# Attention scores of the second query chunk as three rounded passes of split queries and keys

**Profiler page.** The page is one execution under the profiler, slowest core; times in us unless marked ns, Lnnn a source line. Parts: engine busy times, 40 slices in busy tenths (PEclk is TensorE's granted clock), DMA queues, the critical chain, the costliest instruction groups (busy, mean ns, idle before and its releaser), DMA issues. The chain is left out here.

```text
span 1156.4 us, 26607 instructions
## 1 busy us (share of the span) xinstructions
PE 1096.4 (95%) x10046; PEld 937.3 (81%) x10046; DVE 829.5 (72%) x2423; ACT 627.9 (54%) x1607; POOL 209.7 (18%) x246
## 2 busy tenths in 40 slices
PE   6999999999999998999999999977989999998898
PEld 4899899889988998788888888855757777777687
DVE  5777467646764775866777675789987988898454
ACT  5644444444544443554344443456868877786552
POOL 0422132222223221441000000031022012210110
PEclk9999999999999999999999999978889999998899
DMA  9200000000000000301000000020110000000323
GB/s 308 73 25 2 1 2 1 1 1 1 1 1 1 1 1 1 101 1 30 1 1 1 1 2 1 14 77 1 33 34 31 4 34 33 33 2 3 103 70 105
DMA packets 26702, 32.92 MB, mean 28 GB/s; under 512 B 4960, under 2 KB 21968, under 8 KB 26576
## 3 DMA queue, kind: packets, MB, share of 16 engines
q1 hardware_dynamic: 26576, 31.22, 8.8%
HBM read 29.04 MB, written 2.17 MB: 27 GB/s over the span
## 5 line engine op out<-in xcount | busy, mean ns | idle before, releaser
L333 DVE TENSOR_TENSOR a_ps<-a_ps,causal 128x256 f32<-128x256 f32 x128 | 54.7, 427 | 93.4 <-PE a_ps L642 93.4
L1547 PE MATMUL b_ps<-ln_high,b_high 128*128 128x512 f32 x256 | 101.2, 395 | 1.1 <-ACT gate_up_raw L1462 1.1
L692 PE MATMUL a_ps<-a_wo_high,a_oT 128*128 128x256 f32 x512 | 101.2, 282 | 0.1
L1547 PE MATMUL b_ps<-ln_low,b_high 128*128 128x512 f32 x256 | 100.6, 393 | 0.0
L1547 PE MATMUL b_ps<-ln_high,b_low 128*128 128x512 f32 x256 | 100.4, 392 | 0.0
L316 POOL TENSOR_TENSOR a_probs<-a_probs,a_inv 128x256 f32<-128x256 f32 x64 | 40.2, 627 | 331.4 <-DVE a_inv L353 331.4
L1581 PE MATMUL b_ps<-b_wd_high,b_mid 128*128 128x256 f32 x512 | 96.4, 283 | 0.0
L508 ACT CAST a_oT<-a_ps 128x512 fp32r<-128x512 f32 x64 | 37.5, 587 | 106.9 <-PE a_ps L670 106.9
L494 ACT ACTIVATE a_probs<-a_ps,a_negmax 128x128 f32<-128x128 f32 x128 | 47.1, 368 | 89.4 <-DVE a_negmax L339 76.6
L1462 ACT ACTIVATE gate_up_raw<-b_ps 128x512 f32<-128x512 f32 x64 | 37.5, 598 | 95.6 <-PE b_ps L1547 95.5
L1347 DVE TENSOR_TENSOR gate_up_raw<-gate_up_raw,b_ps 128x512 f32<-128x512 f32 x64 | 42.9, 685 | 61.8 <-ACT gate_up_raw L1462 33.9
(11 more groups left out here) (436 smaller groups left out, 3000.7 us busy)
## 6 DMA issues: line engine op xcount, KB each, us to landing
gate_up_raw<-a_scratch SPq DMA_DIRECT2D x8, 768.0 KB, 3.8
gate_up_raw<-in_D_main SPq DMA_DIRECT2D x8, 304.5 KB
x<-in_hidden SPq DMA_DIRECT2D x4, 512.0 KB, 11.2
a_raw<-in_A_q SPq DMA_DIRECT2D x4, 512.0 KB, 8.3
gate_up_raw<-in_A_o SPq DMA_DIRECT2D x1, 2048.0 KB, 13.9
gate_up_raw<-in_B_g SPq DMA_DIRECT2D x1, 2048.0 KB, 12.1
gate_up_raw<-in_B_u SPq DMA_DIRECT2D x1, 2048.0 KB, 9.7
out<-x SPq DMA_DIRECT2D x8, 256.0 KB, 2.7
```

The costliest lines, as they stand in the source:

```text
L333: nc.vector.tensor_tensor(diagonals, diagonals, r.causal[:].rearrange("p (o k) -> p o k", o=1).to_broadcast([P, 2, P]), ALU.add).then_inc( ...
L692: mm = nc.tensor.matmul(ps[:, out_bank(job), 0:HID], opart, wpart, start=(k == 0 and j == 0), stop=(k == QUARTER - 1 and j == len(passes) ...
L1547: mm = nc.tensor.matmul(ps[:, bank, :], wpart, xpart, start=(j == 0), stop=(j == len(passes) - 1))
```

**Old kernel.**

| | before |
|---|---|
| median of 3 runs | 1168.89 us (1160.69 to 1169.45) |
| the profiled execution | 1158.39 us, span 1156.4 us |
| TensorE matmuls | busy 1096.4 us, 95% of the span |
| TensorE weight loads | 937.3 us, 81% |
| VectorE | 829.5 us, 72% |
| ScalarE | 627.9 us, 54% |
| GpSimd | 209.7 us, 18% |
| scores, 256 columns (L642) | from 18.8 to 443.9 us; VectorE's mask (L333) waited 93.4 us in all for them, in 55 waits |

**Reference program.**

```python
q = (hidden_states @ Wq.T).reshape(b, s, NH, HD).transpose(0, 2, 1, 3)
k = (hidden_states @ Wk.T).reshape(b, s, NKV, HD).transpose(0, 2, 1, 3)
v = (hidden_states @ Wv.T).reshape(b, s, NKV, HD).transpose(0, 2, 1, 3)
...
scores = jnp.einsum('bhqd,bhkd->bhqk', qf, kf)
causal = jnp.tril(jnp.ones((s, s), dtype=bool))[None, None]
neg = jnp.finfo(scores.dtype).min
scores = jnp.where(causal, scores, neg)
attn = jax.nn.softmax(scores, axis=-1).astype(v.dtype)
out = jnp.einsum('bhqk,bhkd->bhqd', attn, v_rep)
out = out.transpose(0, 2, 1, 3).reshape(b, s, NH * HD)
return out @ Wo.T + bo
```

**Patch.** The 256-column matmul of each batch and head becomes three passes over rounded parts. For that ScalarE writes a rounded copy of the projected keys (all 512 columns) and of the queries' second chunks, and besides a float32 copy of the first chunks of both; VectorE then subtracts the rounded copy from the accumulator to get the low parts (`k_rests`, `q_rests`). The queries have one buffer in place of two. The new operands need room: half of the low keys and the query parts lie where the second half of the first expert weights (`gate_up_raw`, index 0) is loaded, so that load of 1 MB is cut off from the early one and waits for the last scores. Code that only declares semaphores or addresses is left out below.

```diff
@@ -204,10 +210,24 @@
         wo = next_weights.raw[:, 1].rearrange("p e c f -> p (e c f)").rearrange("p (h n) -> p h n", n=HID)
         bo = sb("bo", [P, 1, HID])
         later = kept.xnT[:].rearrange("p c t -> p (c t)")
-        kT = later[:, 0:NKV * GROUP].rearrange("p (g t) -> p g t", t=GROUP)
-        qT = later[:, NKV * GROUP:(NKV + 2) * GROUP].rearrange("p (s t) -> p s t", t=GROUP)
+        FIRSTS = GROUP_BATCHES * P
+        def rounded(name, shape, offset):
+            return nc.alloc_sbuf_tensor_at("a_" + name, [P] + shape, F32R, offset=offset)
+        k_high = rounded("k_high", [NKV, GROUP], kept.xnT_at)
+        k_first = later[:, NKV * GROUP:NKV * (GROUP + FIRSTS)].rearrange("p (g b t) -> p g b t", g=NKV, t=P)
+        late_at, k_low_size = next_weights.late_at, NKV // 2 * GROUP
+        k_low_homes = [rounded(f"k_low{x}", [NKV // 2, GROUP], at) for x, at in enumerate((r.first_xnT_at, late_at))]
+        q_high, q_low = [rounded(name, [GROUP_BATCHES, P], late_at + (k_low_size + x * FIRSTS) * WORD)
+                         for x, name in enumerate(("q_high", "q_low"))]
+        q_first = next_weights.late_half().rearrange("p e c f -> p (e c f)")[
+            :, k_low_size + 2 * FIRSTS:k_low_size + 3 * FIRSTS].rearrange("p (b t) -> p b t", t=P)
         v_rest = later[:, (NKV + 2) * GROUP:(NKV + 4) * GROUP].rearrange("p (t n) -> p t n", n=NKV * HD)
+        def k_low(g):
+            return k_low_homes[g // 2][:, g % 2, :]
         v_first = ahead.xn[:].rearrange("p t d -> p (t d)").rearrange("p (t n) -> p t n", n=NKV * HD)
         v = [half[:, t, :] for half in (v_first, v_rest) for t in range(GROUP_TILES // 2)]
         negmax = sb("negmax", [P, 2, GROUP_TILES])
@@ -289,12 +309,14 @@
                 sp.dma_start(wo, w_o.rearrange("(h p) n -> p h n", p=P)).then_inc(wo_loaded, 16)
                 sp.dma_start(bo[:, 0, :], b_o.rearrange("(a n) -> a n", a=1).to_broadcast([P, HID])
                              ).then_inc(bo_loaded, 16)
-                next_weights.load(sp, 0)
+                next_weights.load_early(sp)
                 for g in range(GROUPS):
                     sp.wait_ge(r.x_loaded[g], 16)
                 sp.wait_ge(wo_split, SPLITS)
                 next_weights.load(sp, 1)
                 next_weights.load_router(sp)
+                sp.wait_ge(scores_ready, 2 * GROUPS * NH)
+                next_weights.load_late(sp)
             @block.gpsimd
             def _(pool):
@@ -339,6 +361,16 @@
                     nc.vector.tensor_reduce(negmax[:, s, 2 * b + 1:2 * b + 2], ps[:, SC[b], P:QW],
                                             AX_X, ALU.max, negate=True).then_inc(max_ready, 1)
+                def k_rests(i, g):
+                    dve.wait_ge(k_rounded, i * NKV + g + 1)
+                    nc.vector.tensor_tensor(k_low(g), ps[:, PROJ[0], :], k_high[:, g, :].bitcast(F32),
+                                            ALU.subtract).then_inc(k_taken, 1)
+                def q_rests(G):
+                    dve.wait_ge(q_rounded, G + 1)
+                    seconds = ps[:, PROJ[1], :].rearrange("p (b k t) -> p b k t", k=2, t=P)[:, :, 1, :]
+                    nc.vector.tensor_tensor(q_low[:], seconds, q_high[:].bitcast(F32), ALU.subtract).then_inc(q_taken, 1)
                 def copy_pT(G):
                     for b in range(GROUP_BATCHES):
                         dve.wait_ge(pT_ready, 2 * G + b + 1)
@@ -429,8 +461,11 @@
                     dve.wait_ge(L["ln_high_ready"], c + 1)
                     nc.vector.tensor_tensor(ahead.low[0][:, c, :], ps[:, OTB[c], :], ahead.high[0][:, c, :].bitcast(F32),
                                             ALU.subtract).then_inc(L["ln_taken"], 1)
-                for j in range(1, len(BLOCKS_AT)):
+                weight_low(1)
+                k_rests(0, 0)
+                for j in range(2, len(BLOCKS_AT)):
                     weight_low(j)
+                q_rests(0)
                 for i, h in STEPS:
                     G = head(i, h)
                     if h == NH - 1:
@@ -444,8 +479,12 @@
                     invert(G)
                     if G >= 2:
                         split_oT(G - 2)
+                    if h + 1 < NH:
+                        q_rests(G + 1)
                     for job in out_jobs(i, h)[0:1]:
                         add_out(job)
+                    if 1 <= h < NKV:
+                        k_rests(i, h)
                     if i == 0 and 1 <= h <= SPLITS:
                         weight_lows(h - 1)
                     if 5 <= h < 5 + GROUP_TILES:
@@ -456,6 +495,9 @@
                         ln_newton(i)
                     if 10 <= h < 10 + GROUP_TILES:
                         ln_normalise(i, h - 10)
+                    if h == NH - 1 and i < LAST_GROUP:
+                        k_rests(i + 1, 0)
+                        q_rests(G + 1)
                     if h == NH - 1:
                         copy_pT(G)
                         add_out(out_jobs(i, h)[1])
@@ -471,7 +513,9 @@
                     if i >= 1:
                         act.wait_ge(scores_ready, 2 * head(i - 1, (g + 1) * REP))
                         act.wait_ge(M["ln_turned"], DC * i)
-                    nc.scalar.copy(kT[:, g, :], ps[:, PROJ[0], :]).then_inc(k_taken, 1)
+                    nc.scalar.copy(k_high[:, g, :], ps[:, PROJ[0], :])
+                    firsts = ps[:, PROJ[0], :].rearrange("p (b k t) -> p b k t", k=2, t=P)[:, :, 0, :]
+                    nc.scalar.copy(k_first[:, g], firsts).then_inc(k_rounded, 1)
                 def take_v(i, t):
                     act.wait_ge(v_ready, i * GROUP_TILES + t + 1)
@@ -481,9 +525,11 @@
                 def take_q(G):
                     act.wait_ge(q_ready, G + 1)
-                    if G >= 2:
-                        act.wait_ge(scores_ready, 2 * (G - 1))
-                    nc.scalar.copy(qT[:, G % 2, :], ps[:, PROJ[1], :]).then_inc(q_taken, 1)
+                    if G >= 1:
+                        act.wait_ge(scores_ready, 2 * G)
+                    halves = ps[:, PROJ[1], :].rearrange("p (b k t) -> p b k t", k=2, t=P)
+                    nc.scalar.copy(q_high[:], halves[:, :, 1, :])
+                    nc.scalar.copy(q_first, halves[:, :, 0, :]).then_inc(q_rounded, 1)
                 def exps(G, b):
                     s = G % 2
@@ -632,16 +678,20 @@
                     G = head(i, h)
                     pe.wait_ge(q_taken, G + 1)
                     pe.wait_ge(k_taken, i * NKV + h // REP + 1)
-                    q, k = qT[:, G % 2, :], kT[:, h // REP, :]
+                    g = h // REP
                     for b in range(GROUP_BATCHES):
                         if G >= 1:
                             pe.wait_ge(exp_ready, 2 * (G - 1) + b + 1)
-                        nc.tensor.matmul(ps[:, SC[b], 0:P], q[:, chunk(b, 0)], k[:, chunk(b, 0)],
+                        nc.tensor.matmul(ps[:, SC[b], 0:P], q_first[:, b, :], k_first[:, g, b, :],
                                          start=True, stop=True)
-                        nc.tensor.matmul(ps[:, SC[b], P:QW], q[:, chunk(b, 1)],
-                                         k[:, 2 * b * P:(2 * b + 2) * P], start=True, stop=True
-                                         ).then_inc(scores_ready, 1)
+                        keys_of = slice(2 * b * P, (2 * b + 2) * P)
+                        passes = split_passes(q_high[:, b, :], q_low[:, b, :],
+                                              k_high[:, g, keys_of], k_low(g)[:, keys_of])
+                        for j, (qpart, kpart) in enumerate(passes):
+                            mm = nc.tensor.matmul(ps[:, SC[b], P:QW], qpart, kpart,
+                                                  start=(j == 0), stop=(j == len(passes) - 1))
+                        mm.then_inc(scores_ready, 1)
                 def turn(G):
                     pe.wait_ge(probs_ready, G + 1)
@@ -1076,16 +1127,29 @@
...
+    def late_half(self):
+        return self.raw[:, 0, NE // 2:]
+    def load_early(self, sp):
+        sp.dma_start(self.raw[:, 0, 0:NE // 2], self.sources[0][0:NE // 2].rearrange("e (c p) f -> p e c f", p=P)
+                     ).then_inc(self.loaded[0], 16)
+    def load_late(self, sp):
+        sp.dma_start(self.late_half(), self.sources[0][NE // 2:].rearrange("e (c p) f -> p e c f", p=P)
+                     ).then_inc(self.late_loaded, 16)
@@ -1488,6 +1552,8 @@
                     if not following and e == 3:
                         keep(i - 1, 1)
                     mid_highs(g)
+                    if i == 0 and e == 0:
+                        act.wait_ge(gate_up_weights.late_loaded, 16)
                     if i == 0 and e + 2 < NE:
                         take_high(0, e + 2)
                         take_high(1, e + 2)
```

More of the change, by code:

```diff
@@ L26, with next_home @@
 NEG = -1e30
+def next_home(nc):
+    return (nc.sbuf_base + 31) // 32 * 32
 class Resident:
@@ L40, in __init__ @@
         self.ones_row = sb("ones_row", [1, P])
+        self.first_xnT_at = next_home(nc)
```

(12 more changed lines are left out.)

**Effect.** New time over old: 1.0096, so slower.

The changed kernel is slower by about 1%: 1174.93 us, the median of 4 runs (1171.69 to 1178.49), against 1164.79 us for the kernel before in the same session (4 runs, 1160.62 to 1169.45). The ratio is 1.0096, with a 95% interval of 1.0063 to 1.0128, or 11.2 us (7.3 to 14.9). The profiled execution took 1171.69 us; its span is 1169.9 us, against 1156.4 us before.

What follows compares the result with a forecast made beforehand. TensorE was taken to bound attention, so its savings come off the end. 11 us saved less 5 to 6 us lost gave about 6 us off 1168.89, so 1162 us, range 1152 to 1170.

Steps and rivals of the forecast that it cites:

- What bounds the stage: In attention TensorE is the limit, busy 122.23 of 123.00 us, against 83.02 for VectorE and 58.34 for ScalarE.
- The gain of the passes: In attention's scores, three passes of 0.353 us replace a matmul of 0.44, saving 0.087 us 128 times, 11 us.
- VectorE's total: In a 123 us stretch of attention, the added subtractions bring VectorE to about 96 us, still under TensorE.
- The slack of the queries: In an attention head, the query operand has 3 us between copy and use, against about 1 us more latency.
- The start: Before the first scores, the first query's subtraction stands behind all weight splits, the first key's amid them: 2 to 3 us lost.
- the keys' blocking wait: In the first group, VectorE waits for the keys' projection before masking the next scores: 1 us a head, 3 in all.
- The late gate load: After the last scores, the half of the gate weights now loaded there should land behind the last output projections.
- The rival on the other side: Attention: 0.3 us TensorE stalls in 64 heads, 5 us late load, slower start: about 1186 us; over 1% slower: chance 0.07.

**Why the prediction was wrong.**

The prediction forecast 1162 us, 6 us faster than before, with 1152 to 1170 as the range. The measured time is 1174.93 us, slower by 11.2 us by the ratio.

**What bounds the stage: right.** TensorE is the limit in attention. Where the three passes ran with no subtraction on VectorE, attention ended 7.07 us earlier and the kernel gained 6.9 us by the ratio.

**The gain of the passes: there, but smaller.** The prediction saved 0.087 us in each of 128 places, 11 us, by pricing each pass as in a long row of like passes. In the changed kernel a batch's scores fell from 0.65 to 0.58 us, 0.07 us, which makes 9 us. The three passes do not run as such a row: behind the full-precision matmul of the first chunk the first takes 0.20 us from start to start, the next two 0.12 each, 0.44 in all, which is what the replaced matmul took, and the saving shows in the matmul ahead, 0.14 us instead of 0.21. In the kernel without subtractions the later groups' heads were shorter by 0.11 us and not 0.14, and all of attention gained 7.07 us.

**VectorE's total: right, and not what decides.** At most about 96 us of work were forecast for a stretch of 123 us, and it had 89.49.

**The slack of the queries: right for most heads.** About 1 us more of latency was set against 3 us of slack. In heads of the later groups, TensorE never waits for a query's low part. With only the queries' subtractions left in, the kernel needed the same time from the second group to the router as with none (334.02 and 334.10 us).

**The start: seen, too small.** 2 to 3 us were allowed for the first queries' subtraction behind the weight splits. The first scores started 3.80 us later. The clock then cost more: in the windows from 20 to 28 us the granted clock was 0.73 and 0.84 where it had been 1.00, and the first head took 9.85 us instead of 8.75. Putting two splits ahead of the keys' subtraction, and the queries' one ahead of the last split, gave back 4.01 us.

**The failed step** is the term for the keys' blocking wait, "1 us a head, 3 us in all". The prediction saw that VectorE waits there for the keys' projection before it masks the next scores, and priced it too low: in the first group the three heads behind it took 8.30, 10.00 and 7.67 us instead of 6.32, 6.33 and 4.93, 8.4 us in all. Three things were missed:

- The slack was read in a head of the last group, where an output projection of 1.41 us gives VectorE time. The first group's first six heads have none. There the copy of the probabilities (two halves of 0.5 us each) started at 36.43 us, and the values' matmul that reads it at 37.12, before the change: no slack, so any delay of VectorE's chain stops TensorE. The kernel before:

```profile
34.43 0.43 DVE L333 TENSOR_TENSOR a_ps<-a_ps,causal 128x256 f32<-128x256 f32 x1 [1.96 <-PE a_ps L642]
...
36.43 1.01 DVE L347 COPY a_pT<-a_ps 128x384 f32<-128x384 f32 x2
...
37.12 0.67 PE L669 MATMUL a_ps<-a_pT,ln_xn 128*128 128x256 f32 x2
```

- The wait does not only delay the mask. It stops all of VectorE's list. The split of the output weights, 1.2 us a head, used to run before the scores came, in time in which VectorE had nothing else to do (it still idled 1.96 us ahead of the mask), and now ran behind the keys' subtraction, ahead of the mask. With only the split moved back ahead of that subtraction, the stalls fell from 2.2 to 1.0 us and attention ended 4.9 us earlier.
- Behind the second and the third stall TensorE ran at half clock for a time. The timeline of the changed kernel behind the second one, TensorE alone:

```profile
52.30 0.94 PE L719 MATMUL a_ps<-a_pT,ln_xn 128*128 128x256 f32 x2 [2.24 <-DVE a_pT L379]
53.04 0.63 PE L720 MATMUL a_ps<-a_pT,ln_xn 128*128 128x128 f32 x2
53.46 1.06 PE L719 MATMUL a_ps<-a_pT,all_xnT 128*128 128x256 f32 x2
54.32 0.63 PE L720 MATMUL a_ps<-a_pT,all_xnT 128*128 128x128 f32 x2
54.60 0.77 PE L624 MATMUL a_ps<-ln_high,a_w_high 128*128 128x512 f32 x1
55.17 0.63 PE L624 MATMUL a_ps<-ln_low,a_w_high 128*128 128x512 f32 x1
55.60 0.57 PE L624 MATMUL a_ps<-ln_high,a_w_low 128*128 128x512 f32 x1
56.01 0.40 PE L624 MATMUL a_ps<-ln_high,a_w_high 128*128 128x512 f32 x1
56.24 0.39 PE L624 MATMUL a_ps<-ln_low,a_w_high 128*128 128x512 f32 x1
```

The four matmuls of values and probabilities take 2.30 us to the next projection, after the first stall (43.92 to 45.23) they took 1.31. Passes of 512 columns start 0.43 us apart (55.17 to 55.60), then 0.23 (56.01 to 56.24). That is 1.2 GHz and then 2.4 GHz, and the window from 52 to 56 us has a granted clock of 0.57. The Trainium skill ("TensorE: Matmul & The Clock Gate", Part 1) has the throttled state as the default, which activity releases; the trace agrees, since the engine idled 2.24 us before it fell and worked without a break before it rose. Not every stall does it: behind the first, of 2.16 us, the granted clock stayed at 1.00.

**The later groups: missed.** Nothing was forecast for them, and from the second group to the router the changed kernel took 337.22 us, the one without the keys' subtractions 334.02: 3.2 us lost. In the later groups the keys' wait holds back VectorE's list too: the addition of the output projection to x then ends late, and TensorE waits 0.4 to 0.5 us for it ahead of the next keys' projection, twice a group. Two heads a group took about 7.97 us, and 7.34 in the kernel without the keys' subtractions, which had none of these waits.

**The late gate load: right.** The half that loads late was issued at 454.21 us, and the first work of the expert layer moved by the 10.0 us of attention and no more.

**The rival on the other side: right in kind, wrong in place.** It had VectorE's waits as stalls of 0.3 us in each of 64 heads and 5 us for the late load. The stalls came, but as one of 3.99 us ahead of the first scores, three of 2.2 us in the first group and two of 0.4 to 0.5 us in each later one, and the late load cost nothing.

**The main cause** is therefore the 16 subtractions of the keys on VectorE, by their wait for ScalarE's two copies and their place in VectorE's list. With them left out alone, the router, the first work behind attention, started at 457.95 us instead of 472.22, 14.3 us earlier, and the kernel was 0.59% faster than before the change; leaving out the queries' 64 as well let the router start 2.8 us earlier still. Of these 17.1 us together, 3.9 lie ahead of the first scores, 1.1 in the first head, 8.6 in the three heads behind the keys' waits in the first group, 0.3 in the rest of that group and 3.1 in the later groups. With all of the work done and its places in VectorE's list changed, before the first head and for the keys' subtractions, 11.0 of the 17.1 us came back, and the kernel was level with the one before (ratio 0.9988, 0.9963 to 1.0014). So most of the loss is place. The rest is not divided further; a part of it is amount, since with the keys' subtractions moved alone TensorE still waited 0.71 us three times and 0.95 us once in the first group, for VectorE to be through.

**What to carry to other kernels.**

An operation that waits for another engine costs on an in-order engine not its own time but that of all that stands behind it; put work that is ready ahead of it, and work that others wait for ahead of both. Read the slack in the stretch where it is smallest, here the first group, which lacks a step that the others have, and not in a typical one. A stall of TensorE can cost nearly as much again in the clock after it: of two like heads with stalls of 2.2 us, the one behind which the clock fell took 10.00 us and the other 8.30. And a pass priced from a long row of like passes can be too cheap where it runs next to matmuls of another type: three such passes were forecast at 0.353 us and took 0.44 from start to start.

**What the runs showed of the hardware.**

**GpSimd and VectorE slow each other when VectorE reads both its operands from the on-chip buffer and neither from the accumulators, and the one that came first keeps its pace.** The split of the output weights reads two such operands. It took 1.22 us in the changed kernel where GpSimd was idle. Moved ahead of the keys' subtraction, it took 2.07 us: it began at 37.19 us, 0.05 us after a GpSimd instruction that kept its 1.04 us. GpSimd's line of that kernel's timeline:

```profile
37.14 1.04 POOL L340 TENSOR_TENSOR a_probs<-a_probs,a_inv 128x512 f32<-128x512 f32 x1
```

In the kernel before, the split began at 38.25 us, 0.15 us ahead of the same GpSimd instruction, and it is GpSimd's that was longer, 2.02 us; the timeline there:

```profile
38.25 1.28 DVE L372 TENSOR_TENSOR a_wo_low<-gate_up_raw,a_wo_high 128x1024 fp32r<-128x1024 f32 x1
...
38.40 2.02 POOL L318 TENSOR_TENSOR a_probs<-a_probs,a_inv 128x512 f32<-128x512 f32 x1
```

The Trainium skill ("GPSIMD Engine Reference", section Specifications) names contention between GpSimd and VectorE instructions with two such inputs; these rows agree. The first groups of all eight traces say the same. In the two kernels where the split began first, eight times it took 1.20 to 1.28 us and GpSimd's instruction 2.02 us instead of 1.04, or 1.5 instead of 0.61. In the other six GpSimd began first, 18 times, took its 1.04 us, and the split 1.94 to 2.07. Where VectorE read one of its operands from the accumulators, at 37.67 us in the kernel before, it took its usual 0.66 us beside GpSimd's usual 0.61.

**How long TensorE stayed at half clock differed at the same place.** Behind the wait of 3.99 us ahead of the first scores, the clock from 24 to 28 us was 0.84 in the changed kernel and 0.50 in the one with the keys' subtractions moved, whose lists are the same up to there; the first head took 9.85 and 10.98 us. The clock did not fall behind the same stalls either: behind the first wait of 2.16 us for the turned probabilities it stayed at 1.00 in the changed kernel, but was 0.71 and 0.86 in the two windows behind it where only the order ahead of the first head differed. Near the end of the program, behind a wait of 3.4 us in a stage that the change does not touch, it was 0.88 over 28.70 us before the change and 0.75 over 33.60 us after it, for the same 460 matmuls. A difference of 1 us between two single traces of the first group, or of 5 us between two whole ones, can be just this.
